# One ring of four weight pieces, each loaded once, and a feed-forward piece moved into the attention stage

### Which function is being tuned?

```python
def weight_quant(w):
    scale = 1.0 / clip(mean(abs(w)), 1e-5, None)
    return clip(round(w * scale), -1.0, 1.0) / scale      # ternary weights
def bitlinear(x, w):
    return einsum('bsd,hd->bsh', activation_quant(x), weight_quant(w))
...
x = x + xattn(layernorm(x), ctx, ctx, wq, wk, wv, wo)      # scores, softmax, attention
h = bitlinear(layernorm(x), w1)                            # w1: 2048 x 512
x = x + bitlinear(gelu(h), w2)                             # w2: 512 x 2048
```

### What does the change do?

There are four piece buffers in place of two, and each of the eight pieces is loaded once: w1's four pieces after the attention's input rows (x2) have arrived, w2's four each when the piece before it in its buffer has become ternary. The absolute sums move (`ABS_EARLY` and `ABS_LATE` name the pieces of each period), w1's mean is formed in period 1 ahead of the key projection and w2's in period 2 ahead of the output projection. The ternaries are spread over periods 1, 2 and 3 at the four places that `TERN` names. The feed-forward rows lie in the room of used attention weights; three tiles are loaded early and four late. Normalising, quantising, turning and multiplying tile 0 move into the last period, tile 1's quantising follows, and the moments of the late tiles come after the first hidden tile is quantised.

```diff
+    ABS_EARLY = ((), (2, 3), (4, 5), ())
+    ABS_LATE = ((0, 1), (), (6, 7), ())
+    TERN = {1: ((), (0, 1), (2, 3), (4, 5)), 2: ((6,), (7,), (), (8, 9, 10)), 3: ((11,), (12, 13), (14, 15), ())}
-    EARLY = (B - 2) * L // P
+    EARLY = (B - 4) * L // P
...
-        raw = [sb(f"raw{i}", [P, 4 * DM]) for i in range(2)]
+        raw = [sb(f"raw{i}", [P, 4 * DM]) for i in range(PIECES)]
-        xt = sb("xt", [P, NT, DM])
+        xt = room[:, 2 * KD * DM:2 * KD * DM + NT * DM].rearrange("p (n d) -> p n d", n=NT)
...  (SyncE)
+                sp.wait_ge(oT_psum, 2)
+                load_kv(4)
+                load_kv(5)
+                store_rows(0)
                 for p in range(2):
                     sp.wait_ge(t_stored[p], 16 * TURNS // 4)
                 sp.dma_start(w1T[:, :, :], t1_dram, transpose=True).then_inc(w1T_in, 16)
-                store_rows(2)
-                sp.wait_ge(x2_stored, 48)
+                sp.wait_ge(oT_psum, 4)
+                load_kv(6)
+                load_kv(7)
+                store_rows(1)
+                sp.wait_ge(x2_stored, 32)
                 load_tiles(0, EARLY, 0)
...  (GpSimd)
+                pool.wait_ge(xr_in, 16)
+                for i in range(PIECES):
+                    load_piece(i)
+                for i in range(PIECES):
+                    store_turn(2 * i)
+                    store_turn(2 * i + 1)
+                    load_piece(PIECES + i)
+                for t in range(TURNS // 2, TURNS):
+                    store_turn(t)
...  (ScalarE, period)
-                    if j == 0:
-                        sum_abs(0)
-                        sum_abs(1)
+                        for i in ABS_EARLY[j]:
+                            sum_abs(i)
...
-                    if j == 1:
-                        sum_abs(3)
-                        sum_abs(4)
...
                     if j == 0:
                         rstd_of(2, B - 2, 2)
-                        sum_abs(2)
                     if not this:
-                        ffn_rstd(act, 0, EARLY, 1)
+                        act_up(act, 0, 0)
...
                         keep_keys(2 * j + 1, (K[1], K[6], K[7], K[4]))
-                        if j == 1:
-                            for i in (5, 6, 7):
-                                sum_abs(i)
+                        for i in ABS_LATE[j]:
+                            sum_abs(i)
                         softmax(2 * j + 1, 1, K[5])
+                        if j == PAIRS - 1:
+                            ffn_rstd(act, 0, EARLY, 1)
...  (VectorE, period)
                     if not this:
-                        ffn_moments(dve, 0, EARLY)
-                    ternaries(1, 2)
+                        dve_up(dve, 0, 0)
+                    if j == 1:
+                        scales(0)
+                    ternaries(1)
...
                     else:
-                        dve_up(dve, 0, 0)
-                    if j == 1:
-                        scales()
+                        dve_up(dve, 1, 1)
+                    if j == 2:
+                        scales(1)
+                    if j == PAIRS - 1:
+                        ffn_moments(dve, 0, EARLY)
...  (VectorE, feed-forward)
-                dve_up(dve, 1, 1)
-                ffn_moments(dve, EARLY, NT - EARLY)
...
                     if middle:
                         quantise_hidden(t - 1, 1 - p)
+                    if t == 1:
+                        ffn_moments(dve, EARLY, NT - EARLY)
...  (TensorE)
+                def mean_of(w):
+                    pe.wait_ge(wabs_done, PIECES * (w + 1))
+                    for c in range(PIECES):
+                        m = nc.tensor.matmul(K[5][:, w:w + 1], ones[:, :], wsum[:, PIECES * w + c:PIECES * w + c + 1],
+                                             start=(c == 0), stop=(c == PIECES - 1))
+                    m.then_inc(wsum_psum, 1)
...  (between the context part of the back and the key projection of the front)
+                    if not this:
+                        pe_turn_rows(pe, 0)
+                    if j == 1:
+                        mean_of(0)
+                        pe.wait_ge(winv_step, 1)
...  (between turning the second keys and the output projection)
                     else:
-                        pe_turn_rows(pe, 0)
-                    if j == 1:
-                        pe.wait_ge(wabs_done, 2 * PIECES)
-                        (both means)
+                        pe.wait_ge(w1T_in, 16)
+                        pe_up(pe, 0)
+                    if j == 2:
+                        mean_of(1)
...  (before the second scores)
-                        if j == 1:
-                            pe.wait_ge(winv_step, 1)
+                        if j == 2:
+                            pe.wait_ge(winv_step, 3)
```

More of the change, by code:

```diff
@@ L102, in tail_blocks @@
         probT = [sb(f"probT{q}", [P, KC + 1, L]) for q in range(2)]
-        xt = sb("xt", [P, NT, DM])
+        xt = room[:, 2 * KD * DM:2 * KD * DM + NT * DM].rearrange("p (n d) -> p n d", n=NT)
         fstats, fmv = sb("fstats", [P, NT, 6]), sb("fmv", [P, NT, 2])
         flnv, frstd = sb("flnv", [P, NT]), sb("frstd", [P, NT])
-        gl = [r[:, :] for r in raw]
+        gl = [r[:, :] for r in raw[0:2]]
         hn, y = sb("hn", [P, DM]), [sb(f"fy{p}", [P, DM]) for p in range(2)]
@@ L117, in tail_blocks @@
         wv_psum, wo_psum, wvT_ready, woT_ready = sem("wv_psum"), sem("wo_psum"), sem("wvT_ready"), sem("woT_ready")
-        f1_in, f2_in, t_stored = ([sem(f"{n}{i}") for i in range(2)] for n in ("f1_in", "f2_in", "t_stored"))
+        f_in = [sem(f"f_in{i}") for i in range(PIECES)]
+        t_stored = [sem(f"t_stored{i}") for i in range(2)]
         wabs_done, wsum_psum, winv_step = sem("wabs_done"), sem("wsum_psum"), sem("winv_step")
@@ L284, in _ @@
                 sp.dma_start(w2T[:, :, :], t2_dram, transpose=True).then_inc(w2T_in, 16)
+                store_rows(2)
                 store_rows(3)
@@ L301, in _, with load_piece @@
             def _(pool):
-                def load_piece(i, arrived):
+                def load_piece(i):
                     src, k = piece_of(i)
-                    dst = raw[i % 2][:, :].rearrange("p (k d) -> p k d", k=4) if k == 4 else raw[i % 2][:, :]
-                    nc.gpsimd.dma_start(dst, src).then_inc(arrived[i % 2], 16)
+                    t = raw[i % PIECES]
+                    dst = t[:, :].rearrange("p (k d) -> p k d", k=4) if k == 4 else t[:, :]
+                    nc.gpsimd.dma_start(dst, src).then_inc(f_in[i % PIECES], 16)
                 def store_turn(t):
@@ L335, in sum_abs @@
                 def sum_abs(i):
-                    act.wait_ge(f1_in[i % 2], 16 * (i // 2) + 16)
+                    act.wait_ge(f_in[i % PIECES], 16 * (i // PIECES) + 16)
                     due(act, wabs_done, i)
-                    nc.scalar.activation(w2T[:, 0:4, :].rearrange("p h d -> p (h d)"), raw[i % 2][:, :],
+                    nc.scalar.activation(w2T[:, 0:4, :].rearrange("p h d -> p (h d)"), raw[i % PIECES][:, :],
                                          ACT.Abs, accum_out=wsum[:, i:i + 1]).then_inc(wabs_done, 1)
@@ L416, in _ @@
                     period(j, j < PAIRS, j > 0)
-                act_up(act, 0, 0)
                 act_gelu(act, 0, 0)
@@ L420, in _ @@
                 act_gelu(act, 1, 1)
-                ffn_rstd(act, EARLY, NT - EARLY, 2)
                 def ffn_period(t, p, up, middle, turn, down):
@@ L437, in ffn_period @@
                         nc.scalar.activation(hq, gl[1 - p], ACT.Copy, bias=-ROUND).then_inc(hq_ready, 1)
+                    if t == 1:
+                        ffn_rstd(act, EARLY, NT - EARLY, 2)
                 run_ffn(ffn_period)
@@ L446, in ternary @@
                     weight = i // PIECES
-                    src = raw[i % 2][:, 2 * DM * half:2 * DM * (half + 1)]
+                    src = raw[i % PIECES][:, 2 * DM * half:2 * DM * (half + 1)]
                     if half == 0:
-                        dve.wait_ge(f2_in[i % 2], 16 * (i // 2) + 16)
+                        dve.wait_ge(f_in[i % PIECES], 16 * weight + 16)
                     nc.vector.tensor_scalar(src, src, winv[:, weight:weight + 1], -1.0, ALU.mult, ALU.max).then_inc(tern_step, 1)
@@ L455, in ternary, with scales @@
                     nc.vector.tensor_scalar(tern[half][:, :], src, ROUND, None, ALU.subtract).then_inc(tern_ready, 1)
-                def scales():
-                    dve.wait_ge(wsum_psum, 1)
-                    nc.vector.tensor_scalar(wscale[:, :], K[5][:, 0:2], 1.0 / (H * DM), Q_EPS, ALU.mult, ALU.max)\
+                def scales(w):
+                    dve.wait_ge(wsum_psum, w + 1)
+                    nc.vector.tensor_scalar(wscale[:, w:w + 1], K[5][:, w:w + 1], 1.0 / (H * DM), Q_EPS, ALU.mult, ALU.max)\
                         .then_inc(winv_step, 1)
-                    dve.wait_ge(winv_step, 1)
-                    nc.vector.reciprocal(winv[:, :], wscale[:, :]).then_inc(winv_step, 1)
```

(18 more changed lines are left out.)

### What did one profiled run look like?

How to read it: one execution, slowest core, us unless ns; L and a number is a source line. 1 busy time by engine, 2 the same in 40 slices (tenths; PEclk the granted TensorE clock), 3 DMA queues, 4 the chain that set the end, 5 groups by cost and what they waited for, 6 DMA issues and landing times. The chain is left out here.

```text
span 834.6 us, 12409 instructions
## 1 busy us (share of the span) xinstructions
PE 703.7 (84%) x4248; PEld 586.4 (70%) x4248; DVE 610.9 (73%) x673; ACT 556.2 (67%) x1543; POOL 372.6 (45%) x242
## 2 busy tenths in 40 slices
PE   4888699998998999989984696859379989984995
PEld 4788598797896987978963465739349779652442
DVE  5559799999999999999999995150115654627883
ACT  2539999999999999999999762432201011117882
POOL 1317478689687786886877961000001201000000
PEclk9989799999999999999998698979769999898998
DMA  9820200302002003020027002952422495611001
GB/s 249 281 101 1 89 2 2 111 1 89 24 0 89 22 1 111 0 89 22 0 89 265 18 22 64 245 152 103 153 90 93 151 251 175 186 38 47 27 26 38
DMA packets 38068, 73.39 MB, mean 88 GB/s; under 512 B 19361, under 2 KB 20385, under 8 KB 35970
## 3 DMA queue, kind: packets, MB, share of 16 engines
q1 hardware_dynamic: 33410, 51.82, 19.8%
q0 software_dynamic: 4608, 20.97, 8.1%
HBM read 57.17 MB, written 11.42 MB: 82 GB/s over the span
## 5 line engine op out<-in xcount | busy, mean ns | idle before, releaser
L1025 POOL TENSOR_TENSOR h<-h,bc 128x896 f32<-128x896 f32 x126 | 263.4, 2090 | 131.2 <-DVE h L1467 72.5
L1156 ACT ACTIVATE dA<-dt,a_neg 128x111 f32<-128x111 f32 x1024 | 292.6, 376 | 9.0 <-DVE h L1467 7.9
L1467 DVE TENSOR_TENSOR_SCAN h<-dA,u 128x896 f32<-128x896 f32 x128 | 257.1, 2010 | 11.7 <-ACT dA L1156 11.7
L1293 PE MATMUL yb<-h,ident 128*128 128x224 f32 x736 | 168.2, 377 | 28.3 <-POOL h L1029 13.1
L1293 PEld LDWEIGHTS yb<-h,ident 128*128 128x128 f32 x736 | 142.8, 202 | 46.7 <-issue 15.4
L1450 DVE TENSOR_TENSOR u<-u,bc 128x896 f32<-128x896 f32 x128 | 140.5, 1098 | 4.9 <-DVE u L1437 1.3
L1227 PE MATMUL pre<-hT,w_in 128*128 (+1 forms) x960 | 113.1, 278 | 1.8 <-DMA w_in<-in_L_attn_W_in_dram 1.5
L1227 PEld LDWEIGHTS pre<-hT,w_in 128*128 128x128 f32 x960 | 112.8, 195 | 2.2 <-issue 1.6
L1029 POOL TENSOR_TENSOR h<-h 128x448 f32<-128x448 f32 x70 | 79.3, 1133 | 5.5
L1304 PE MATMUL pre<-w_out,ym 128*112 128x512 f32 x128 | 58.3, 597 | 8.1 <-ACT z L1118 7.2
L1244 PE MATMUL pre<-hid,diag 128*128 128x112 f32 x512 | 59.8, 276 | 3.0 <-ACT hid L1067 3.0
(11 more groups left out here) (177 smaller groups left out, 971.2 us busy)
## 6 DMA issues: line engine op xcount, KB each, us to landing
raw<-in_L_ffn_w_dram POOLq DMA_DIRECT2D x16, 1024.0 KB, 9.6
bc<-bc_dram SPq DMA_DIRECT2D x8, 1792.0 KB, 6.4
kv<-in_ctx_dram SPq DMA_DIRECT2D x6, 750.0 KB
w_in<-in_L_attn_W_in_dram SPq DMA_DIRECT2D x8, 512.0 KB, 6.6
t_dram<-tern POOLq DMA_DIRECT2D x16, 256.0 KB, 4.4
w_out<-in_L_attn_W_out_dram SPq DMA_DIRECT2D x1, 2048.0 KB, 13.9
x_dram<-x SPq DMA_DIRECT2D x8, 224.0 KB, 2.3
w_in<-x_dram SPq DMA_DIRECT2D x1, 1792.0 KB, 22.3
```

Of the source, the lines that this page charges most:

```text
L1025: i = nc.gpsimd.tensor_tensor(states, states, of_states(bc[p], 1, k), ALU.mult)
L1156: i = nc.scalar.activation(dA[:, k % RA, (c * NU + n) * L + 1:(c * NU + n + 1) * L], dt[p][:, ct, 1:L], ACT.Exp, scale=a_neg[:, ct, state: ...
L1293: i = nc.tensor.matmul(yb[g % 2][:, 0:NC * L].rearrange("p (c t) -> p c t", c=NC), ident[:, :], h[:, k % RH, :, n, :], start=False, skip_g ...
L1467: nc.vector.tensor_tensor_scan(states, dA[:, k % RA, :], u[:, k % RU, 0:NC * NU * L], 0.0, ALU.mult, ALU.add).then_inc(scan_done, 1)
```

### How fast was the old version?

| | |
|---|---|
| median of three runs | 833.73 us (833.02 to 834.58) |
| profiled execution | 836.5 us, span 834.6 us |
| TensorE busy in the span | 703.7 us (84%) |
| VectorE, ScalarE, GpSimd busy | 610.9, 556.2, 372.6 us |
| bytes over all DMA queues | 73.39 MB |
| 540 to 560 us: TensorE busy, granted clock | 9.63 of 20 us, 0.74 |
| 600 to 620 us: TensorE busy, granted clock | 10.52 of 20 us, 0.53 |
| 680 to 700 us: TensorE busy, granted clock | 20.00 of 20 us, 1.00 |

### Did it help?

The edit saved 3.0% of the run time.

The kernel after takes 808.94 us (median of four runs, 806.04 to 809.37) beside 833.38 us of the kernel before: a ratio of 0.970, 95% interval 0.967 to 0.974. The two profiled executions (spans 834.6 and 807.6 us) lie 27.0 us apart, the medians 24.4 us; what follows splits the 27.0.

The account below looks back on a forecast made before the run. TensorE was taken to set the pace of the attention pairs, its stops lengthening the span; 17.2 + 3.1 + 6.4 + 3.6 - 5 = 25 us, plus some 4 us of clock, gave 804 us, 8 times in 10 between 795 and 814.

Parts of the forecast that it names:

- The stop of period 1 goes whole, and the projection behind it returns to 6.87 us: Period 1: TensorE's 17.2 us wait for absolute sums vanishes; output projection falls from 9.97 to 6.87 us, another 3.1 us.
- only split and moved: Periods 1 and 2: the matrix products of the two means are split and moved; no gain was counted.
- The rows of x2 come before VectorE asks, and one sum leaves the path: Period 0: the statistics' 4.4 us wait for x2 goes and one 1.99 us absolute sum leaves; together 6.4 us.
- A new stop of about 5 us in period 2: Period 2: TensorE waits for ScalarE's sums of pieces 6 and 7, two at 1.99 us, about 1 us behind; costs 5 us.
- The ternaries fit in idle time: Periods 1 to 3: the ternaries were taken to fit in VectorE's idle time; no cost was counted.
- The forecast of the other side: Ternary stores queue behind piece loads, VectorE holds TensorE some 10 us in each of three periods, period 2's stop grows: 838 us.
- 3.6 us in the feed-forward stage: Feed-forward stage: quantising fits in the wait for the last rows; 3.4 us of moments follow instead of 7.0 us of work.
- A higher clock around stops that vanish: Around the vanishing stops: TensorE's higher clock should add some 4 us of gain.

### Why the prediction came out as it did

The main cause of the 24 us is that TensorE's longest stop is gone. Before, it stood 17 us in period 1 until ScalarE had summed the last three weight pieces, which came late through two buffers, and then ran the two means in 3.57 us and the output projection in 9.97 us, for the most part at half its clock (a granted clock of 0.50 from 605 to 618 us, 0.88 from 618 to 622). The change moves the sums of the second weight out of that place. With those three sums and their first loads alone taken out of the old kernel, and its second loads and most of its traffic kept, it took 814.3 us, 0.974 of before (0.971 to 0.978), and period 1 lasted 45.0 us in place of 66.9. With the whole change it lasts 44.6.

Point by point, as the prediction had put it:

- *The stop of period 1 goes whole, and the projection behind it returns to 6.87 us: 20.3 us.* Both came as forecast, and the period gained 22.3 us. The rest is that the means, taken as "only split and moved", had run at the low clock too: they took 3.57 us before, w1's mean alone takes 0.81 us in period 1 now, and both together took 1.68 us where the three sums were left out. The wait for w1's scale and a key projection of 6.32 us in place of 6.07 take back 0.5 us.
- *The rows of x2 come before VectorE asks, and one sum leaves the path: 6.4 us.* The mechanism was right: VectorE no longer waits for the rows, and TensorE's wait there fell from 10.4 to 4.2 us, 6.2 of the 6.4. With the pieces no longer held back period 0 went back from 32.5 to 37.1 us. Period 0 gained 5.0 us and not 6.2, as the two parts of the scores behind the stop of 4.2 us took 5.34 and 1.19 us at a lowered clock (0.55 from 550 to 555 us) where they had taken 4.37 and 0.78; in a second profile of the new kernel they took 4.47 and 0.79, and period 0 gained 5.7 us. What the forecast did not see is that this gain can be paid back: in two of four profiles with the pieces held back, the second piece came late enough to delay a softmax, and period 1 took 4.0 and 4.2 us more. The load of x2 took 22.3 us before and 23.6 us in the new kernel with the pieces not held back, and 9.7 or 12.2 us with them held back. The Trainium skill's page "DMA: Bandwidth & Descriptors", in "Queues, rings and completion order", says that each DMA engine takes turns between the queues that have work, a packet at a time; by that rule loads of another queue slow the x2 rows, and the traces agree: 22.3 and 23.6 us with piece loads beside it, 9.7 and 12.2 us without.
- *A new stop of about 5 us in period 2.* It is there, 5.2 us long, and with two sums cut short it fell to 1.9 us. This is the step that was mis-sized: the clock was left out of it. Mean and projection behind the stop took 1.86 and 8.81 us, against 0.81 and 6.87 us in period 1, another 3.0 us; in a second profile 1.87 and 9.63 us, another 3.8 us. The mean itself, 0.8 us, had been in period 1. That period 2 grew by only 4.8 us is due to a gain outside the sum, and that is luck: the old period ended with a stop of 4.2 us, when VectorE, held by a ternary whose store had not landed, was late with x2. It is gone; VectorE's idle time ahead of its ternary writes fell from 5.2 to 0.5 us.
- *The ternaries fit in idle time.* They do: no wait of TensorE for one is left. The forecast of the other side, stores behind loads that hold VectorE some 10 us a period, did not come; a store lands in 2.4 us now, 4.4 before.
- *3.6 us in the feed-forward stage, as quantising goes into the wait for the last rows.* VectorE's work behind the arrival fell from 6.98 to 3.65 us, as forecast. But four tiles are loaded there in place of two, in 5.45 us in place of 3.81, so 1.7 us are left.
- *A higher clock around stops that vanish: some 4 us.* No row had been named for this term. Period 3 gained 1.5 us, of which 1.45 us are its first turning of keys (2.73 us behind the old stop, 1.28 now). The stretch to the last x2 rows gained 2.3 us: the first feed-forward piece fills a gap of nearly 4 us there, and the projection takes 6.88 us in place of 8.33. With the piece put back the kernel took 2.8 us longer by the medians, with intervals that just meet. Of these 3.8 us some 3 are clock, about what was forecast, but the clock behind the two stops that remain, 1.4 us more in period 0 (0.1 in the second profile) and 3.0 to 3.8 us in period 2, was not set against them.

So the forecast of 804 us was some 4 to 5 us too low against 808.9 and 808.2 us. The large terms were in the right place; the stop of period 2 was priced without its clock, and a stop of 4.2 us that the sum did not hold, and that vanished, hid about as much.

What stays open: how often a late second piece pays back the gain of period 0, which two of four profiles show, and why the load of x2 takes 12.2 us in those two; and how much of the 24 us is the ring itself. Loading once was not tried alone, since the order of the sums depends on it. Old loads through four buffers gave 7 of the 24 us, so most needs the second weight's sums to leave period 1, and the ring is one way to have it so.

### What carries over to other kernels?

Price a stop of the matrix engine as its length and the slower work behind it, and read that second part from the row after the stop, in its slow and its full form. When a change splits one stop into smaller ones, each can pay the second part again, and by an amount that varies from one execution to the next. A load that the critical path asks for soon should not share the DMA engines with bulk that is needed much later, but what is held back has a deadline too.

### What did the runs show of the hardware?

The price of the low clock grew far less than the length of the stop. Behind 17.0 us of waiting it was 4.9 us (means and projection 3.57 and 9.97 us, against 1.68 and 6.96 us without the stop), and behind 7.3 us, where the old loads went through four buffers, 3.3 us (3.57 and 8.35 us). Behind 5.2 us it was 3.0 us in the first profile of the new kernel and 3.8 to 4.1 us in three others with the same wait; behind only 1.9 us, where two sums were cut short, it was still 2.0 us (1.05 and 8.66 us, against 0.81 and 6.87). In that last case the granted clock was 1.00 in the 3 us that held the wait, and 0.79 and 0.65 in the two stretches after it, when TensorE was busy throughout: it fell behind the stop, not in it. In the stop of 17.0 us it was 0.50 while TensorE still waited.

The Trainium skill's page "Advanced Engine Details and Errata", in "Clock Domains", says that TensorE's clock is gated to 1.2 GHz when it is idle. The trace of the kernel before agrees for the long stop: the granted clock was 0.50 of 2.4 GHz from 600 to 605 us, with TensorE idle.
